# Two transformer layers on one core: token lists from prefix counts, keys by DMA, both expert products in one step, and unread products on the PE

### Which function is being tuned?

```python
def balanced_assignment(scores):
    T, E = scores.shape
    C = T // E
    taken = jnp.zeros((T,), dtype=bool)
    parts = []
    for e in range(E):
        s = jnp.where(taken, -jnp.inf, scores[:, e])
        _, idx = jax.lax.top_k(s, C)
        parts.append(idx)
        taken = taken.at[idx].set(True)
    return jnp.concatenate(parts)
...
routed = feat[sort_by_expert].reshape(E, C, D)
h = layer_norm(routed, ln_g, ln_b)
h = jax.nn.gelu(jnp.einsum('ecd,edf->ecf', h, w1) + b1[:, None, :])
h = jnp.einsum('ecf,efd->ecd', h, w2) + b2[:, None, :]
out = routed + h
...
x = _layernorm(x + _L1_ffn_ref(...), axis=-1)
```

### What was edited?

An expert's list is no longer made by one-hot comparisons of every token's rank with 128 places (DVE), factors on POOL and 32 products on PE. Instead PE forms prefix counts of the taken tokens down each column, DVE compares 512 ranks with the column bases once, PE and a Sign on ACT compare ranks with prefixes, and eight small products give the token numbers, which ACT copies. The keys of experts 1 to 6 are stored to DRAM once and loaded, spread to all partitions, by DMA, where PE spread them by a product per expert. Up and down product of expert e-2 now both run in step e. ACT takes the means that POOL negated. In rounds 0 and 6 to 10 of each step from the second on, PE runs one more 128x512 bf16 product (three in the second step) whose result nobody reads. The order of the last part behind the search is changed as shown (old functions whose first line alone is shown are removed; they stand in full above): the products of three experts are left there, where the down product of a fourth was too, both lists are made ahead of the fetches, and the output norm of expert 3 also moves to DVE.

```diff
-            for dst, n in ((runmean, "runmean"), (pick[0:B * E], "pick"), (tie[0:B * E], "tie"), (iota, "iota"), 
-                           (column, "column"), (later_col[0:NT], "later_col"), (rank_in, "rank_in"), (sel, "sel")):
+            for dst, n in ((runmean, "runmean"), (pick[0:B * E], "pick"), (tie[0:B * E], "tie"), (ranks5[0:NT], "ranks5"),
+                           (prefix, "prefix"), (later_col[0:NT], "later_col"), (col_step[0:NT], "col_step"), (sel, "sel"),
+                           (reach[0][NT:NT + 2], "rank_rows"), (reach[1][NT:NT + 2], "rank_rows")):
                 sp.dma_start(dst, I[n]).then_inc(late_consts, 16)
             sp.wait_ge(table_ready, 1)
...
+            def load_keys(k, e):
+                dst, loaded = ((khi, hi_loaded), (klo, lo_loaded))[k]
+                sp.dma_start(dst[e % 2],
+                             key_dram[k].rearrange("(b e) n -> e b n", e=E)[e].partition_broadcast(WAYS)).then_inc(loaded[e % 2], 16)
+            sp.wait_ge(keys_ready, 1)
+            sp.dma_start(key_dram[0], keyhi[0:B * E]).then_inc(keys_stored, 16)
+            sp.dma_start(key_dram[1], keylo[0:B * E]).then_inc(keys_stored, 16)
+            sp.wait_ge(keys_stored, 32)
+            for e in range(1, E - 1):
+                if e >= 3:
+                    sp.wait_ge(hi_read, e - 1)
+                load_keys(0, e)
+                if e >= 3:
+                    sp.wait_ge(lo_read, e - 1)
+                load_keys(1, e)
             for buf in range(2):
...
+            def keep_clock(n):
+                for i in range(n):
+                    mm(bank[4][:], onesb[:], b2rows.rearrange("p e d -> p (e d)")[:, 0:S], start=True, stop=True)
...
-            def sum_columns(e):
...
-            def find_ranks(e):
...
-            def find_tokens(e, half):
...
+            def both(e):
+                return 8 if e == 6 else e + 1
+            def sum_prefixes(e):
+                pe.wait_ge(taken_copied, both(e))
+                out_of = small[0:NT, 128 + e % 2 * 130:128 + e % 2 * 130 + 129]
+                mm(out_of, taken[e % 2][:, 1:NT + 1], prefix[:, 0, 0:129], start=True, stop=False)
+                mm(out_of, taken[e % 2][:, 0:NT], prefix[:, 1, 0:129], start=False, stop=True).then_inc(prefixes_summed, 1)
+            def find_bases(e):
+                pe.wait_ge(prefixes_copied, both(e))
+                mm(small[0:NT, 40 + e % 2:41 + e % 2], later_col[0:NT], upto[e % 2][0:NT, 128:129], start=True, stop=True).then_inc(bases_found, 1)
+            def compare_ranks(e):
+                pe.wait_ge(columns_chosen, e + 1)
+                bk = bank[0] if e == 7 else bank[4]
+                mm(bk[:], upto[e % 2][0:NT + 2, 0:P], reach[e % 2][0:NT + 2], start=True, stop=True).then_inc(ranks_compared, 1)
+            def find_tokens(e):
+                pe.wait_ge(below_found, e + 1)
+                if e >= 6:
+                    pe.wait_ge(bases_copied, 8)
+                if e == 7:
+                    pe.wait_ge(places_ready, 7)
+                for t in range(T):
+                    ts = slice(t * P, (t + 1) * P)
+                    mm(small[:, 48 + t:49 + t], below_rank[e % 2][:, ts], halves[:, 0:1], start=True, stop=False)
+                    last = mm(small[:, 48 + t:49 + t], reach[e % 2][0:NT, ts], col_step[0:NT, 0:1], start=False, stop=True)
+                last.then_inc(tokens_found, 1)
...
-                pe.wait_ge(ranks_copied, 2 * (8 if e >= 5 else e + 2))
-                if e >= 6:
-                    pe.wait_ge(places_ready, 8)
                 pe.wait_ge(expert_rows_loaded[e % 4], 16 * T * (e // 4 + 1))
                 if e >= 1:
...
                 last.then_inc(rows_turned, 1)
...
-            DOWN = [range(0, 1), (), range(1, 5), range(5, 9), range(9, 12), range(12, 14), range(14, 15), range(15, 16),
-                    range(16, 18), range(18, 20), range(20, 21)]
+            DOWN = [(), range(0, 3), (), (), (), (), range(3, 6), range(6, 10), range(10, 14), range(14, 18), range(18, 21)]
             for e in range(E - 1):
                 for n in range(ROUNDS):
                     pe.wait_ge(counts_ready, ROUNDS * e + n + 1)
                     mm(bank[(ROUNDS * e + n) % 2][:, 0:WAYS], acc[:, 0:1].to_broadcast([P, P]), way[:], start=True, stop=True).then_inc(totals_ready, 1)
-                    if n == 0:
-                        if e >= 1:
-                            pe.wait_ge(lo_read, e)
-                        to_ways(bank[4], keylo, e)
-                    if n == 1 and e < E - 2:
-                        pe.wait_ge(hi_read, e + 1)
-                        to_ways(bank[2], keyhi, e + 1)
+                    if e == 0 and n == 0:
+                        to_ways(bank[4], keylo, 0)
                     if e >= 1:
                         if n == 1:
                             find_taken(e - 1)
                         if n == 2:
-                            sum_columns(e - 1)
+                            sum_prefixes(e - 1)
                         if n == 3:
-                            find_ranks(e - 1)
-                        if n in (6, 7):
-                            find_tokens(e - 1, n - 6)
+                            find_bases(e - 1)
+                        if n == 5:
+                            compare_ranks(e - 1)
+                        if n == 6:
+                            find_tokens(e - 1)
                     if e >= 2:
-                        if n == 4:
+                        if n == 0:
                             rows_transpose(e - 2)
-                        if n == 5:
-                            expert_up(e - 2, 0)
-                        if n >= 8:
-                            expert_up(e - 2, n - 7)
-                    if e >= 3:
-                        expert_down(e - 3, DOWN[n])
+                        if 2 <= n < 6:
+                            expert_up(e - 2, n - 2)
+                        expert_down(e - 2, DOWN[n])
+                    if e >= 1 and (n == 0 or n >= 6):
+                        keep_clock(3 if e == 1 else 1)
             find_taken(6)
             find_taken(7)
-            expert_down(4, range(0, 5))
-            sum_columns(6)
-            sum_columns(7)
-            expert_down(4, range(5, 13))
-            find_ranks(6)
-            find_ranks(7)
-            expert_down(4, range(13, 21))
             rows_transpose(5)
-            for f in range(FC):
-                expert_up(5, f)
-            for half in range(2):
-                find_tokens(6, half)
-            for half in range(2):
-                find_tokens(7, half)
+            sum_prefixes(6)
+            sum_prefixes(7)
+            find_bases(6)
+            find_bases(7)
+            expert_up(5, 0)
+            compare_ranks(6)
+            expert_up(5, 1)
+            compare_ranks(7)
+            find_tokens(6)
+            expert_up(5, 2)
+            find_tokens(7)
+            expert_up(5, 3)
             expert_down(5, range(21))
             for e in (6, 7):
...
+            def prefixes_copy(e):
+                act.wait_ge(prefixes_summed, both(e))
                 if e >= 2:
-                    act.wait_ge(ranks_found, e - 1)
...
+                    act.wait_ge(ranks_compared, e - 1)
...
+            def bases_copy(e):
+                act.wait_ge(bases_found, both(e))
                 if e >= 2:
-                    act.wait_ge(values_ready, e - 1)
-                    act.wait_ge(picks_ready, 4 * (e - 1))
-                rk = bank[6][:, 128 + e % 2 * NT:128 + (e % 2 + 1) * NT]
-                A(ranki[e % 2], rk, Cp, bias=2048.0).then_inc(ranks_copied, 1)
-                A(rankf[e % 2], rk, Cp, bias=2048.0).then_inc(ranks_copied, 1)
+                    act.wait_ge(columns_chosen, e - 1)
+                A(base[e % 2][0:NT], bank[6][0:NT, 40 + e % 2:41 + e % 2], Cp).then_inc(bases_copied, 1)
+            def below_sign(e):
+                act.wait_ge(ranks_compared, e + 1)
+                if e >= 2:
+                    act.wait_ge(tokens_found, e - 1)
+                bk = bank[0] if e == 7 else bank[4]
+                A(below_rank[e % 2], bk[:], ACT.Sign, bias=rhalf, scale=-1.0).then_inc(below_found, 1)
+            def tokens_copy(e):
+                act.wait_ge(tokens_found, e + 1)
+                A(tokensi[:, e * T:(e + 1) * T], bank[6][:, 48:48 + T], Cp).then_inc(places_ready, 1)
...
                 taken_copy(e - 1)
-                columns_copy(e - 1)
+                prefixes_copy(e - 1)
+                if e >= 2:
+                    hidden_gelu(e - 2, 0)
+                bases_copy(e - 1)
+                for f in range(1, FC):
+                    if e >= 2:
+                        hidden_gelu(e - 2, f)
+                below_sign(e - 1)
+                tokens_copy(e - 1)
                 if e >= 4:
                     out_norm(e - 4)
-                ranks_copy(e - 1)
-                if e >= 2:
-                    rows_copy(e - 2)
-                    for f in range(FC):
```

(161 more changed lines are left out.)

80 lines of the change are left out of this document (21 added, 59 removed).

### What does the profiler show before the change?

One profiled execution on the slowest core, in us unless ns is written; L12 is line 12 of the kernel. 1 busy time (PEld: TensorE's weight loads), 2 busy tenths in 40 slices (PEclk: granted clock), 3 DMA queues, 4 the chain that ended last, 5 costly groups with the idle time before them and its releaser, 6 DMA issues.

```text
span 1059.6 us, 19769 instructions
## 1 busy us (share of the span) xinstructions
PE 767.1 (72%) x5447; PEld 483.7 (46%) x5448; DVE 613.1 (58%) x2141; ACT 441.6 (42%) x1080; POOL 403.3 (38%) x570
## 2 busy tenths in 40 slices
PE   2556999998898989850999995375662438877763
PEld 1222444444454545330999995233330124555552
DVE  5553868786776878336243332436533787888322
ACT  2003766665564666720666663243451001333411
POOL 6000332546463545653000002675714032455573
PEclk8556999999999999975999998667885555887877
DMA  7752333443333343213122222173310000011110
GB/s 166 153 88 41 68 68 60 94 70 86 73 82 67 76 83 67 64 54 126 55 67 63 66 64 70 51 233 105 97 41 20 0 20 20 24 35 34 30 58 23
DMA packets 77442, 73.17 MB, mean 69 GB/s; under 512 B 15632, under 2 KB 67728, under 8 KB 76944
## 3 DMA queue, kind: packets, MB, share of 16 engines
q1 hardware_dynamic: 67456, 52.96, 21.8%
q0 software_dynamic: 6656, 14.69, 4.7%
q10 hardware_dynamic: 3264, 4.74, 2.0%
HBM read 47.05 MB, written 25.30 MB: 68 GB/s over the span
## 4 chain that ended last, share of the span: by engine, by line
PE 43%; DVE 18%; DMA 9%; SPq 9%; POOL 8%; issue 8%; ACT 4%; DVEq 0%; POOLq 0%; ACTq 0%
PE bank L848 6%; PE bank L839 6%; DMA arena<-in_xT 4%; PE bank L671 4%; PE bank L620 4%; SPq L468 4%; PE bank L644 3%; PE bank L985 3%; POOL arena L1449 3%; PE bank L1003 3%; DVE arena L2002 3%; SPq L449 2%; PE bank L924 2%; DVE M L1625 2%; DVE arena L2030 1%
## 5 line engine op out<-in xcount | busy, mean ns | idle before, releaser
L1119 ACT ACTIVATE arena<-bank 128x512 f32<-128x512 f32 x320 | 187.9, 598 | 168.7 <-PE bank L644 166.2
L620 PE MATMUL bank<-arena 96*128 96x384 bf16 (+3 forms) x512 | 145.9, 325 | 60.2 <-DMA arena<-k_dram 23.2
L1623 DVE TENSOR_REDUCE M<-bank 128x1 f32<-128x512 f32 x128 | 87.6, 688 | 98.4 <-PE bank L621 93.6
L1395 POOL TENSOR_SCALAR_AFFINE_SELECT arena<-arena 128x512 f32<-128x512 f32 (+1 forms) x160 | 83.6, 543 | 147.8 <-ACT arena L1119 147.5
L1449 POOL DMA_INDIRECT arena<-ys_dram,yrow x64 | 61.3, 958 | 178.6 <-DMA ys_dram<-arena 161.0
L644 PE MATMUL bank<-arena 128*128 128x384 bf16 (+3 forms) x512 | 123.1, 303 | 3.8 <-ACT arena L1119 3.4
L620 PEld LDWEIGHTS bank<-arena 96*128 96x128 bf16 x512 | 52.1, 102 | 148.6 <-issue 62.6
L621 PE MATMUL bank<-mask_a,identb 128*128 128x128 bf16 x512 | 103.3, 233 | 0.0
L1175 ACT ACTIVATE arena<-bank,arena 128x128 f32<-128x128 f32 x288 | 82.3, 368 | 47.8 <-PE bank L839 47.7
L671 PE MATMUL bank<-arena,Vaug 128*32 128x512 f32 (+3 forms) x1024 | 96.3, 450 | 0.0
L848 PE MATMUL bank<-w,arena 128*128 x576 | 79.3, 281 | 0.4 <-DVE arena L1903 0.4
(11 more groups left out here) (270 smaller groups left out, 1459.0 us busy)
## 6 DMA issues: line engine op xcount, KB each, us to landing
arena<-q_dram SPq DMA_DIRECT2D x108, 64.0 KB
arena<-k_dram SPq DMA_DIRECT2D x108, 64.0 KB
arena<-xs_dram SPq DMA_DIRECT2D x72, 64.0 KB, 1.8
ys_dram<-arena SPq DMA_DIRECT2D x72, 64.0 KB, 1.6
xn_dram<-arena SPq DMA_DIRECT2D x8, 512.0 KB, 3.3
q_dram<-arena SPq DMA_DIRECT2D x27, 128.0 KB, 1.7
k_dram<-arena SPq DMA_DIRECT2D x27, 128.0 KB, 1.8
arena<-in_xT SPq DMA_DIRECT2D x9, 256.0 KB, 8.6
```

The lines of the kernel that those rows point to most:

```text
L620: mm(bk[:, cols:cols + w], QP[buf][0:MROW, h, t * P:(t + 1) * P], KP[buf][0:MROW, h, 0:w], start=True, stop=False)
L1119: A(PR[:, q % 2, k, :], bank[2 + u % 2][:], ACT.Exp, scale=SCALE).then_inc(exps_ready, 1)
L1395: last = g.affine_select(out=x, in_=x, compare_op=ALU.is_ge, fill=0.0, base=0, pattern=[[0, int(x.shape[1])], [1, P]], channel_multiplier=-1)
L1623: last = v.tensor_reduce(M[:, 3, h:h + 1], bk[:], AX.X, ALU.max)
```

### How long did it take before?

| what | value |
| --- | --- |
| time, median of 3 runs | 1056.19 us (1054.43 to 1058.09) |
| time of the profiled execution | 1061.41 us |
| span of the profiled execution | 1059.6 us |
| mean granted PE clock | 0.824 |
| PE busy | 767.1 us, 72% of the span |
| DVE busy | 613.1 us, 58% |
| ACT busy | 441.6 us, 42% |
| POOL busy | 403.3 us, 38% |

### What did the forecast say?

The round chain DVE, PE, DVE was taken to bound a search step, and lists, POOL's indirect DMAs and experts on PE the end. 26 + 1 + 15 - 1 = 41 us less gave 1015 us, between 996 and 1036.

### Faster or slower?

Run time went down by 3.5%.

The changed kernel took 1028.82 us as the median of four runs (1014.85 to 1039.86) beside 1057.14 us for the kernel before, 28 us less by the medians. Two of its four runs, 1033.82 and 1039.86 us, showed a lower mean granted clock (0.83 against 0.85) and are left out of the ratio. The ratio is 0.9647, with a 95% interval of 0.9607 to 0.9687, so 33 to 42 us less.

The account below looks back on a forecast made before the run.

Parts of the forecast that it names:

- six search steps behind the first: Second to seventh search step: from 24.0 us each to 19.7, giving back 26 us together.
- 15 behind the search: After the last search result: expert 6 begins 20 us earlier, POOL takes some back, 15 us gained.
- new settings: Settings added ahead of the search, put at a cost of about 1 us.
- work taken out of the round chain: Full search steps: spreading products and one-hot comparisons removed from the DVE, PE, DVE chain leave 17 to 18 us.
- two spreading products: PE in each full step: each holds the next total back 2.00 us at 0.50 clock, about half at full clock.
- the one-hot comparisons on VectorE: DVE in two rounds of a full step: 1.29 us a pair, lengthening those rounds by about 1 us each.
- bare rounds: Round chain of a full step once the removed work is gone, put at 17 to 18 us.
- a small addition: Unread products on PE, in gaps of the rounds, about 0.2 us each at full clock.
- The size of a step: Each of the six search steps after the first: put at 19.7 us instead of 24.0.
- the wait of up products for gelus: PE in the search steps: up products still wait for gelus; a reason for 19.7 us, without its own size.
- The way to the other side: Full steps fall to 0.50 clock, PE needs 26 to 28 us each, about 1062 us; slower was given 0.04.
- the list of expert 6: Behind the search: without POOL's factors it should take about 10 us, its fetch and landing 7 to 8.

### Why was the prediction right about the time and wrong about most of its source?

**The forecast.** It was 1015 us, 41 us less, from 26 us in the six search steps behind the first, 1 in the first, 15 behind the search, less 1 for new settings. The ratio of 0.9647 (0.9607 to 0.9687) amounts to 37 us, the medians of all runs to 28. By stage the profiles gave 21.7 us in the six steps, 0.7 in the first and 15.5 behind the search. For the settings the trace shows half a us of memsets on GpSimd ahead of the search and nothing that waits for them. The profiled execution took 1014.85 us, which meets the 1015 by chance: eight runs of this kernel went from 1014.56 to 1039.86 us.

**Main cause.** The search became shorter mainly because TensorE ran most of its steps at 2.4 GHz, where it had spent a part of each old full step at 1.2 GHz: 20.4 us a step at a granted clock of 1.00 against 24.0 us at 0.79. Without the unread products the changed kernel's steps fell to 0.60 to 0.66 and took 25.1 to 26.0 us (fourth to sixth), and the search took 160.3 us, against 140.3 with them and 162.7 in the old kernel. A second execution of the changed kernel shows it by itself: the step took 26.6, 24.0, 21.8 and 20.4 us at 0.62, 0.79, 0.92 and 1.00, and TensorE's busy time in it grew from 14.97 to 21.49 us from the highest clock to the lowest, about as much as the step. Of the 22.4 us by which the search shrank, 18.1 lie in the third to seventh step, where this holds. The 0.7 us in the first step and 3.6 us in the second come from the removed work itself: without the unread products the second step took 18.5 us against 22.6 in the old kernel, both at 0.50.

**The step that failed: work taken out of the round chain as the source of the full steps' gain.** The prediction priced two spreading products on TensorE and the one-hot comparisons on VectorE, got 17 to 18 us of bare rounds, and took the unread products as a small addition to 19.7 us. Its prices fit the second step, where no up products run yet: there the spreading products put back cost 2.8 us and the comparisons 2.2. They do not carry over to the five steps behind it, which the forecast treated alike. The new step at 0.79 took 24.0 us, as the old one at 0.79: what the removal saves at that mean clock, the new order, with up and down products in one step, takes back (which of its waits does so was not separated). At a like clock the spreading products are worth about 1.7 us of such a step, an estimate from steps at 0.79, 0.86 and 0.92, and the comparisons 0.4 us at 0.92.

Removal also counted as a condition of the clock. With the spreading products back, the clock fell to 0.60 to 0.86 in the third to sixth step, and the search took 170.6 us; all ten runs of that kernel had mean clocks of 0.822 to 0.835, against 0.832 to 0.861 in the eight of the changed one. With the comparisons put back the search took 158.3 us at mean clocks of 0.828 to 0.840; that range overlaps with the changed kernel's, so there the comparisons as the reason are likely and not shown. And the unread products put alone into the old kernel did nothing (ratio 0.9995, interval 0.9961 to 1.0029; third to seventh step at 0.57 to 0.85). In the profiled executions neither half held the full clock without the other.

The Trainium skill's page "TensorE: Matmul & The Clock Gate" (Part 1: The HAM clock gate) says that "the default state is throttled, and activity releases the throttle". The rows agree at the two ends: 0.50 in the first step, with TensorE busy 4.08 of 18.90 us, and 1.00 in later ones with 14.91 of 20.40 us. Busy time by itself does not tell the level: without the unread products a step was busy for 20.04 of 26.00 us, at 0.61.

**The size of a step.** It was put at 19.7 us and came to 20.4 at full clock, with an average of 20.2 over the six. That the two are close is in part luck. The 17 to 18 us of bare rounds do not follow from the prices given: 24.0 less 2 to 4 us for spreading and 2 for the comparisons leaves 18 to 20, and the first step, nearly bare, took 18.9 us. The forecast then took the full clock for granted, which gave most of the gain, without a term for it. It had named the wait of up products for gelus, but with no size of its own: an up product and its gelu take 1.90 us a round where the bare round takes 1.47, and behind them come the Sign of the list and the first products of the down sum, which delay a total once more.

**The way to the other side.** It said 26 to 28 us a step if the clock fell to 0.50, and about 1062 us. The length was near for three steps (25.1 to 26.0 us at 0.60 to 0.66 without the unread products), the time was not: that kernel took 1032.74 us, ratio 0.9755 (0.9676 to 0.9835). Its second and third step stayed at 18.5 and 21.7 us, so that the six came to 23.6 us on average, and its end was 14 us shorter than the old one, which does not hang on the clock of the search.

**Behind the search: right in size, and where it said.** The forecast was that the list of expert 6 comes sooner and POOL's (GpSimd's) indirect DMAs take some of it back. The time to its first fetch went from 21.9 to 7.2 us; from there to the last scatter 46.3 and 45.5 us passed, now with POOL carrying the chain. Two terms were off and partly made up for each other: the list was put at 10 us and took 7.2, and from the first fetch to the expert's transposes it allowed 7 to 8 us where 14.6 passed, in part because TensorE waited 5.16 us for the output norm of expert 3. So expert 6 began 17.1 us sooner where 20 was said. Every profiled execution with the new end needed 59.4 to 61.0 us there, at whatever clock in the search, and both with the old end 73.8 and 75.0.

**What stays open.** Why one execution of the same program keeps the clock from the third step on (0.92 there) and another does not (0.62) was not settled. In both the clock fell to 0.50 less than 3 us into that step (at 853.8 and 858.2 us); in the first it was back at 857.2 us, 6 us into the step, in the other only at 878.6, 23 us into it. Over eight runs of the changed kernel the times went from 1014.56 to 1039.86 us, with a mean of 1026.9; without the unread products four runs had a mean of 1033.6 and lay between 1027.39 and 1041.62. So over all executions the products are worth less than the 20 us of the two profiles, and the 7 us between the means are not clear of the spread. The Trainium skill's page "TensorE: Matmul & The Clock Gate" (What's actually happening) calls it "run-variable" how many products at a kernel's start pass before the clock rises. The two executions agree in kind, in a later stage: the clock rose 6 and 23 us into the same step, with 12 us of search between them. How much of the removed work would show at an unbroken full clock in the old order was not tried either, since no run had that.

### What carries over to other kernels?

Where TensorE takes turns with another engine, read the granted clock by stage before pricing removed work by durations: a stage at 0.79 has its products at two prices, and less work can lower the clock and lengthen the stage, as can more. The saving from removed work that shows in a thin step need not show in a full one: here it was 4 us in the second step and nothing at a like mean clock in the later ones. Products that nobody reads are a trial and not a rule: in the old order of this kernel they did nothing, and in the new one their effect differs so much between executions that it has to be measured over many. When a list or index comes sooner, look at the queue that uses it: here the end moved from waiting for lists to POOL's row of indirect DMAs, 45.5 us from the first fetch to the last scatter.

### What did the runs show of the hardware that was not expected?

Taking work from TensorE went with a slower TensorE: in one execution each, the step with 84 products took 25.1 to 26.0 us at 0.60 to 0.66, the step with six more of them, unread, 20.4 us at 1.00. It is not the count of products that decides: with 93, the spreading products put back among them, steps had 0.60 and 0.86, and in another execution of the 90 they had 0.62, 0.79, 0.92 and 1.00. Nor is it one gap: 1.01 us without a product, followed by a few thin ones, stood right ahead of a fall from 1.00 to 0.50 that lasted from about 887.3 to 894.1 us, while gaps of 1.16 and 0.99 us in the same step of the changed kernel were followed by no fall.
